# Attention inside a macaron block: packed query and key projections, DMA copies into place, paired score and context banks

**Profile.** One profiled execution on the slowest core, in us unless ns is written; L12 is line 12 of the kernel. 1 busy time (PEld: TensorE's weight loads), 2 busy tenths in 40 slices (PEclk: granted clock), 3 DMA queues, 4 the chain that ended last, 5 costly groups with the idle time before them and its releaser, 6 DMA issues.

```text
span 1063.0 us, 17122 instructions; the slowest of 8 cores (1057.7 to 1063.2 us)
## 1 busy us (share of the span) xinstructions
PE 1012.6 (95%) x6278; PEld 451.5 (42%) x6278; DVE 551.8 (52%) x1013; ACT 549.1 (52%) x838; POOL 188.3 (18%) x186
## 2 busy tenths in 40 slices
PE   3999999999999999899899999999999999999998
PEld 1444444454434444334344444444444444444443
DVE  6568979654555546556378970022120433734523
ACT  2335354267888888778795454333333353341321
POOL 2021423400000002110020136591000000123030
PEclk9999999999999999999899999999999999999999
DMA  9983377643111008460083899974400026041212
GB/s 171 211 216 74 86 145 162 122 99 71 32 25 27 18 9 138 67 105 10 8 259 91 113 136 143 203 145 79 78 3 1 1 40 119 1 119 80 41 80 80
DMA packets 94832, 95.90 MB, mean 90 GB/s; under 512 B 67872, under 2 KB 75168, under 8 KB 93344
## 3 DMA queue, kind: packets, MB, share of 16 engines
q0 software_dynamic: 20256, 52.74, 27.0%
q1 hardware_dynamic: 74496, 42.07, 16.6%
HBM read 91.94 MB, written 16.78 MB: 102 GB/s over the span
## 4 chain that ended last, share of the span: by engine, by line
PE 71%; DVE 16%; DMA 6%; issue 4%; ACT 2%; SPq 1%; POOL 0%; DVEq 0%; ACTq 0%; POOLq 0%
PE ub L932 11%; PE db L1476 10%; PE db L1442 10%; PE sd L1087 7%; PE ct L1132 6%; PE db L381 6%; PE db L355 5%; PE db L369 5%; DMA wv<-wvT 4%; PE ub L942 4%; DVE st L420 3%; PE db L1455 3%; PE ub L984 2%; DVE st L1573 1%; DVE S L1570 1%
## 5 line engine op out<-in xcount | busy, mean ns | idle before, releaser
L1100 ACT ACTIVATE AT<-sd 128x512 bf16<-128x512 f32 (+3 forms) x384 | 170.2, 512 | 11.0 <-PE sd L1087 10.9
L1106 ACT ACTIVATE AT<-sd 128x1024 bf16<-128x1024 f32 (+1 forms) x128 | 124.4, 972 | 57.8 <-PE sd L1087 56.1
L1525 ACT ACTIVATE HM<-db,csts 128x512 bf16<-128x512 f32 x128 | 80.8, 684 | 138.8 <-PE db L1442 138.8
L1476 PE MATMUL db<-HM,f2U 128*128 128x512 bf16 x512 | 120.3, 379 | 2.0 <-ACT HM L1525 2.0
L1442 PE MATMUL db<-P,f1V 128*128 128x512 bf16 x512 | 120.5, 379 | 0.2 <-ACT P L1513 0.2
L1132 PE MATMUL ct<-AT,VA 128*64 128x512 bf16 (+3 forms) x640 | 88.3, 353 | 8.6 <-DVE AT L1114 5.7
L1087 PE MATMUL sd<-Qr,Kr 64*128 64x512 bf16 (+3 forms) x640 | 88.7, 352 | 1.1 <-ACT AT L1106 0.5
L1476 PEld LDWEIGHTS db<-HM,f2U 128*128 128x128 bf16 x512 | 49.9, 98 | 62.9 <-issue 3.7
L1621 DVE CAST P<-db 128x1024 bf16<-128x1024 f32 x4 | 4.9, 1225 | 137.9 <-PE db L1476 137.9
L1442 PEld LDWEIGHTS db<-P,f1V 128*128 128x128 bf16 x512 | 50.0, 98 | 61.0 <-issue 1.2
L932 PE MATMUL ub<-x1T,Wq 128*64 128x512 bf16 x512 | 70.1, 385 | 1.6 <-DVE tta L409 1.6
(11 more groups left out here) (162 smaller groups left out, 1387.0 us busy)
## 6 DMA issues: line engine op xcount, KB each, us to landing
S<-xs POOLq DMA_DIRECT2D x32, 512.0 KB, 12.6
xs<-X SPq DMA_DIRECT2D x4, 2048.0 KB, 9.1
x_out<-S SPq DMA_DIRECT2D x15, 512.0 KB, 2.6
wr<-wrT POOLq DMA_DIRECT2D x4, 1024.0 KB, 18.5
wv<-wvT POOLq DMA_DIRECT2D x4, 1024.0 KB, 26.7
X<-x_in SPq DMA_DIRECT2D x2, 2048.0 KB, 14.6
f1V<-fc1V POOLq DMA_DIRECT2D x16, 256.0 KB, 8.1
f2U<-fc2U POOLq DMA_DIRECT2D x32, 128.0 KB, 6.2
```

What stands on the lines that cost most here:

```text
L1100: m = act.activation(AT[q % 4][:, TB * s + off:TB * (s + 1)], SD[:, b0 + off:b0 + TB], AF.Exp, scale=0.125).then_inc(a_exp, 1)
L1106: act.activation(c3(AT[q % 4])[:, :, off:TB], SD[:, b0:b0 + 2 * TB].rearrange("p (s t) -> p s t", t=TB)[:, :, off:TB], AF.Exp, scale=0.125 ...
L1476: m = pe.matmul(DB[2 + p2 // 2][:, TB * (p2 % 2):TB * (p2 % 2 + 1)], f2U[ic // 8][:, 512 * (ic % 8) + 128 * p2:512 * (ic % 8) + 128 * (p2 ...
L1525: m = act.activation(HM[i % 4][:, TB * e:TB * (e + 1)], DB[job_db[("H", b, i)]][:, TB * e:TB * (e + 1)], AF.Gelu_apprx_tanh, bias=scol("fc ...
```

**Starting point.**

- time, median of 3 runs: 1065.73 us (1065.47 to 1065.78)
- profiled execution: its time, its span: 1065.22 us, 1063.0 us (cores 1057.7 to 1063.2)
- TensorE matmul busy: 1012.6 us (95%)
- VectorE, ScalarE, GpSimd busy: 551.8, 549.1, 188.3 us
- instructions that touch `AT`: from about 240 to 570 us

**Computes.**

```python
def _L0_attn_ref(hidden_states, ...):
    x = _layernorm(hidden_states, ln1_g, ln1_b)
    Q = jnp.einsum('bsd,dhr,hre->bhse', x, q_U, q_V) + q_b[None, :, None, :]
    Pk = jnp.einsum('bsd,dhr->bhsr', x, k_U)
    Pv = jnp.einsum('bsd,dhr->bhsr', x, v_U)
    K = jnp.einsum('bhsr,hrd->bhsd', Pk, k_V) + k_b[None, :, None, :]
    V = jnp.einsum('bhsr,hrd->bhsd', Pv, v_V) + v_b[None, :, None, :]
    scores = jnp.einsum('bhse,bhte->bhst', Q, K) * scale
    scores = jnp.where(causal[None, None], scores, -1000000000.0)
    attn = jax.nn.softmax(scores, axis=-1)
    ctx = jnp.einsum('bhst,bhtd->bhsd', attn, V)
    attn_out = ctx.transpose(0, 2, 1, 3).reshape(B, S, D) @ out_U @ out_V + out_b
    h = hidden_states + attn_out
    x2 = _layernorm(h, ln2_g, ln2_b)
    hmid = jax.nn.gelu(x2 @ fc1_U @ fc1_V + fc1_b, approximate=True)
    return h + hmid @ fc2_U @ fc2_V + fc2_b

x = x + 0.5 * _L0_ffn_ref(_layernorm(x), W_r, W_k, W_v, mu_r, mu_k)
x = x + _L0_attn_ref(_layernorm(x), ...)
x = x + 0.5 * _L0_ffn_ref(_layernorm(x), W_r, W_k, W_v, mu_r, mu_k)
```

**Change tried.**

- Query and key projections are packed: 16 heads x 48 = 768 columns are 6 chunks of 128 (`NM`), no longer 8 padded pairs. Each evicted chunk goes to a staging tile `QS`, and DMAs (`sp_shift`) copy the rows of each head to partition 0 or 64 of one of four tiles `QK`.
- The merging moves to the key side (`Wk` = kU·G), the key bias is added at the eviction by a vector that a DMA puts in order through HBM (`sp_kbias`). The term of the query bias becomes a factor exp(0.125·...) of each value row: a 49th column per head in the value projection, one small exponential (`act_w`) and one multiplication (`dve_w`) for each block of values.
- Scores have 4 banks, two for a tile, for 5 before; each tile has one exponential instruction. Before, 3 tiles of 5 had two.
- Contexts alternate between two banks `CT`, for one before.
- The plan's ratios and due steps, the buffers' places and the order of later weight loads differ; the last weight products `W` are planned with the rest. The merged key weights of the first four pairs are made ahead of the attention phase (12 early units for 5).

```diff
-        kUp[:, p, :, 64 * s:64 * s + RQ] = kU[:, h, :].reshape(CH, 128, RQ).transpose(1, 0, 2)
+    g["qU"] = np.ascontiguousarray(
+        qU.reshape(CH, 128, NM, 128).transpose(1, 2, 0, 3).reshape(128, -1))
...
-    Qr = [at("Qr%d" % i, T, BF16, 24 + 8 * i) for i in range(2)]
-    Kr = [at("Kr%d" % i, T, BF16, 28 + 8 * i) for i in range(2)]
+    QK = [at("QK%d" % i, 2 * T, BF16, (24, 32, 128, 176)[i]) for i in range(4)]
+    QS = [at("QS%d" % j, 2 * TB, BF16, 144 + 2 * j) for j in range(NB)]
...
-        SD = ps.enter_context(nc.psum_tensor("sd", [128, 5 * TB], F32))
-        CT = ps.enter_context(nc.psum_tensor("ct", [128, TB], F32))
+        SD = ps.enter_context(nc.psum_tensor("sd", [128, 4 * TB], F32))
+        CT = [ps.enter_context(nc.psum_tensor("ct%d" % i, [128, TB], F32)) for i in range(2)]
...
-    early = [("G", 0), ("G", 1), ("qb",), ("Wq", 0, 0), ("Wq", 0, 1)]
-    prelude = [("Q", 0, 0), ("K", 0, 0)] + [("V", 0, t) for t in range(4)]
+    early = [("G", 0), ("G", 1), ("kb",), ("cc",)] + [("Wk", p, h) for p in range(4) for h in range(2)]
+    prelude = [("K", 0, 0), ("Q", 0, 0)] + [("V", 0, t) for t in range(4)]
+    RATIO = (1.4, 1.18, 1.15, 1.15, 1.1, 1.09, 1.08, 1.05)
...
+    def chunk_jobs(m):
+        since = (0, 11, STEPS, 2 * STEPS, 3 * STEPS, 4 * STEPS)[m]
+        first = (0, 1, 2, 4, 5, 6)[m]
+        return [(since, step_of(first, j, 0) - 3, (kind, m, j)) for j in range(NB) for kind in "KQ"]
...
-    fill(jobs, 11, STEPS * 7 - 1, lambda g: 1.31 if g < STEPS * 4 else 1.225)
-    fill([(STEPS * 7, STEPS * 8 - 2, ("W", hc, h)) for hc in range(6) for h in range(2)],
-         STEPS * 7, STEPS * 8 - 2, lambda g: 1.12)
+    jobs += [(STEPS * 6 + 10, STEPS * 8 - 2, ("W", hc, h)) for hc in range(6) for h in range(2)]
+    fill(jobs, 11, STEPS * 8 - 2, lambda g: RATIO[g // STEPS])
...
+        elif kind in ("Q", "K"):
+            n, j = u[1], u[2]
+            if n:
+                dve.wait_ge(d_sh[j], 16 * moves(n))
+            if kind == "Q":
+                m = dve.tensor_copy(QS[j][:, 0:TB], bank[:, :])
+            else:
+                if n == 0 and j == 0:
+                    dve.wait_ge(d_kb, 48)
+                m = dve.tensor_scalar(QS[j][:, TB:2 * TB], bank[:, :], kbq[:, n:n + 1], None, ALU.add)
...
+    def act_w(act, g, j):
+        v4 = va4(g, j)[:, :, HQ]
+        act.activation(v4, v4, AF.Exp, scale=0.125)._wait_ge(
+            u_ev, done("V", g, 4 * j + 3)).then_inc(v_w, 1)
+    def dve_w(dve, g, j):
+        v4 = va4(g, j)
+        dve.tensor_tensor(v4[:, :, 0:HQ], v4[:, :, 0:HQ],
+                          v4[:, :, HQ:HQ + 1].to_broadcast([128, 64, HQ]),
+                          ALU.mult)._wait_ge(v_w, 4 * g + j + 1).then_inc(v_sc, 1)
...
-        return (2 * q + s) % 5
-    def split(q):
-        return q % 2 == 1 or q % 5 == 2
+        return (2 * q + s) % 4
...
-            pe.wait_ge(u_ev, max(done("Q", p, j), done("K", p, j)))
+            pe.wait_ge(d_sh[j], 16 * moves((96 * (p + 1) - 1) // 128 + 1))
...
-            pe.wait_ge(a_exp, exps[q - 2, 0])
+            pe.wait_ge(a_exp, q - 1)
...
-                          Kr[p % 2][64 * s:64 * s + 64, 128 * i:128 * (i + 1)],
-                          Qr[p % 2][64 * s:64 * s + 64, TB * j + off:TB * (j + 1)],
+                          QK[p % 4][64 * s:64 * s + RQ, T + 128 * i:T + 128 * (i + 1)],
+                          QK[p % 4][64 * s:64 * s + RQ, TB * j + off:TB * (j + 1)],
...
-            m = pe.matmul(CT[64 * s:64 * s + 64, off:TB],
+            m = pe.matmul(CT[k % 2][64 * s:64 * s + 64, off:TB],
...
+    def sp_shift(sp, n, j):
+        sp.wait_ge(u_ev, max(done("Q", n, j), done("K", n, j)))
...
+        for h, i, r, k in head_rows(n):
+            q0 = 64 * (h % 2) + i
+            sp.dma_start(
+                QK[h // 2 % 4][q0:q0 + k, :].rearrange("p (a t) -> p a t", a=2)[:, :, TB * j:TB * (j + 1)],
+                QS[j][r:r + k, :].rearrange("p (a t) -> p a t", a=2)).then_inc(d_sh[j], 16)
     def sp_phase1(sp):
-        for k in range(32):
-            sp_pack(sp, k)
+        for g in range(STEPS * NP + NORM):
+            for u, i0, i1 in slots[g] if g < STEPS * NP else []:
+                if u[0] == "Q" and i1 == CH:
+                    sp_shift(sp, u[1], u[2])
+            for k in range(32):
+                if last_step[k] + NORM == g:
+                    sp_pack(sp, k)
```

More of the change, by code:

```diff
@@ L19 @@
 HQ = 24
+NM = 6
+VC = 8 * (RQ + 1)
 NP = 8
@@ L130, in prep_host @@
     addb("tri", (q[None, :] >= q[:, None]).astype(np.float32))
-    addb("qb", vec_cols(_f32(inputs["L0_attn_q_b"]).reshape(-1)))
+    addb("kb", vec_cols(kb.reshape(-1)))
+    qbd = np.zeros((128, NH), np.float32)
+    for h in range(NH):
+        qbd[64 * (h % 2):64 * (h % 2) + DH, h] = qb[h]
+    addb("qbd", qbd)
     pad = np.zeros((128, 32 - HQ), np.float32)
-    pad[:, 0] = 1.0
     addb("vpad", pad)
@@ L216, in build_program @@
     halo = [const("halo%d" % i, CH, BF16) for i in range(2)]
-    qbias = const("qbias", NP, F32)
+    kbp, kbq, cc16 = const("kbp", NP, F32), const("kbq", NM, F32), const("cc16", NH, F32)
+    WB = [const("WB%d" % i, CH * 8, BF16) for i in range(2)]
     pbias = const("pbias", 4, F32)
@@ L271, in build_program @@
     zu = [at("zu%d" % i, D, BF16, (192, 194, 172, 174)[i]) for i in range(4)]
[L273 to L277, removed]
+    wk3 = [at("wk3%d" % i, 4 * D, BF16, (128, 152)[i]) for i in range(2)]
+    wr3 = [at("wr3%d" % i, 4 * D, BF16, (120, 104)[i]) for i in range(2)]
+    wv3 = [at("wv3%d" % i, 4 * D, BF16, 64 + 8 * i) for i in range(2)]
+    f3.zT = [at("zTb%d" % i, CH * TB, BF16, (184, 160)[i]) for i in range(2)]
+    f3.XR = [at("XRb%d" % i, CH * TB, BF16, (176, 56)[i]) for i in range(2)]
     f3.XK = at("XKb", CH * TB, BF16, 40)
@@ L327, in build_program @@
     d_tr = [sem("d_tr%d" % i) for i in range(4)]
-    d_qV, d_kV, d_vV, d_vU = sem("d_qV"), sem("d_kV"), sem("d_vV"), sem("d_vU")
-    d_qu = [sem("d_qu%d" % i) for i in range(2)]
-    d_ku = [sem("d_ku%d" % i) for i in range(2)]
+    d_hV = sem("d_hV")
+    d_vU = [sem("d_vU%d" % i) for i in range(2)]
+    d_qU = [sem("d_qU%d" % i) for i in range(3)]
+    d_ku = [sem("d_ku%d" % p) for p in range(4)]
+    d_sh = [sem("d_sh%d" % j) for j in range(NB)]
+    d_kb = sem("d_kb")
     d_oU, d_oV = sem("d_oU"), sem("d_oV")
     d_pk = [sem("d_pk%d" % b) for b in range(NB)]
-    d_s = [sem("d_s%d" % t) for t in range(NT)]
+    d_s = d_ku + d_qU + [sem("d_s%d" % t) for t in range(7, NT)]
+    reloaded = [48 if t < 7 else 16 for t in range(NT)]
     d_acc = [sem("d_acc%d" % b) for b in range(NB)]
@@ L599, in sp_tr, with sp_kbias @@
             sp.dma_start_transpose(dst[:, :, 128 * k:128 * (k + 1)], zt[k][:, :]).then_inc(d_tr[k], 16)
+    def sp_kbias(sp):
+        sp.wait_ge(u_ev, done("kb"))
+        for s in range(2):
+            sp.dma_start(kbs.rearrange("(p s r) -> s r p", s=2, r=RQ)[s],
+                         kbp[64 * s:64 * s + RQ, :],
+                         allow_slow_non_contiguous=True).then_inc(d_kb, 16)
+        sp.wait_ge(d_kb, 32)
+        sp.dma_start(kbq[:, :], kbs.rearrange("(m r) -> r m", r=128),
+                     allow_slow_non_contiguous=True).then_inc(d_kb, 16)
     def sp_spill(sp, b):
@@ L621, in sp_phase0 @@
             sp_tr(sp, "B", b)
-        sp_spill(sp, NB - 1)
+        sp_kbias(sp)
+        sp_shift(sp, 0, 0)
         sp_tr(sp, "B", NB - 1)
@@ L643, in pe_phase0 @@
                 if b == NB - 1:
-                    for u in early[2 * t:2 * t + 2]:
+                    for u in early[3 * t:3 * t + 3]:
                         pe_unit(pe, u)
@@ L760, in dve_phase0 @@
             dve_unit(dve, u)
+        dve_w(dve, 0, 0)
     F0.hz = sem("f0_hz")
@@ L785, in cost @@
     def cost(u):
-        return {"V": 384, "Wq": 512, "A": 512, "ob": 2400, "bo": 3072, "fb": 3200}.get(u[0], 512) + 6.0
+        return {"V": 392, "Wk": 512, "A": 512, "ob": 2400, "bo": 3072, "fb": 3200}.get(u[0], 512) + 6.0
     def room(g, ratio):
@@ L806, in fill @@
                 left -= cost(tail[2])
-            while left > 0:
+            while left > 0 or (cur and due <= g) or any(x[1] <= g for x in long):
                 if cur is None:
@@ L815, in fill @@
                     cur, due, i = x[2], x[1], 0
-                n = min(matmuls(cur) - i, max(1, round(left / cost(cur))))
+                n = matmuls(cur) - i
+                if due > g:
+                    n = min(n, max(1, round(left / cost(cur))))
                 slots[g].append((cur, i, i + n))
@@ L915, in pe_unit @@
                 c = 4 * u[2] + i
-                m = pe.matmul(bank[:, 128 * i:128 * (i + 1)], qUT[p % 2][:, 128 * c:128 * (c + 1)],
+                m = pe.matmul(bank[:, 128 * i:128 * (i + 1)], kUT[p][:, 128 * c:128 * (c + 1)],
                               Gs[:, 128 * p:128 * (p + 1)], start=True, stop=True)
         elif kind in ("Q", "K"):
-            p, j = u[1], u[2]
-            if p == 0 and i0 == 0:
+            n_, j = u[1], u[2]
```

(160 more changed lines are left out.)

201 lines of the change are left out of this document (103 added, 98 removed).

**Outcome.** Run time went up by 3.4%.

The kernel after the change takes 1098.8 us (median of 4 runs), against 1065.8 us before; the ratio of the means is 1.0337, 95% interval 1.0261 to 1.0412. One of the four runs took 1111.5 us, with two cores of one die at a lower clock (0.953 and 0.958); without it the ratio is 1.031.

A forecast was written before the change was run, and what follows sets the result against it. Attention was taken as bound by TensorE (about 295 us after the change) with ScalarE close (287), lasting 311 us: about 19 us won, plus 1 to 2 for the context bank. So 1065.7 - 21 = about 1045 us, range 1033 to 1058.

The forecast's parts named there:

- What the projections save: Query and key projections in the attention stage: six chunks replace eight, removing a quarter of 139.7 us of TensorE, 34.9 us.
- Nearly all of it on the path: Attention stage: nearly all of the 34.9 us saved would shorten the kernel, since TensorE has no slack there.
- the first pair: First pair of heads in the attention stage, with its projections: an estimated 43 us after the change.
- the phase before: Attention stage before the change: taken to last from about 240 to 570 us, some 330 us, with TensorE setting its pace.
- its own 311 us: Attention stage after the change: 268 us for seven pairs plus 43 for the first, about 19 us won of 35.
- The steady part: Seven of eight pairs in the attention stage: 268 us, from 7 x 36 / 0.94.
- the 94%: Share of time ScalarE spent in exponentials near the stage's end, 9.43 of 10 us, assumed for seven of eight pairs.
- an estimate of 287: ScalarE's exponentials in the attention stage: one instruction per tile brings them from 294.6 to an estimated 287 us.
- The second context bank: Contexts in the attention stage: the wait for the first bank's transpose falls away, gaining 1 to 2 us.
- The rival: Attention stage: row copies land after scores want them, costing 48 us, ending near 1080 us; slower was given 0.09.

**Why the prediction was wrong.**

The prediction was 1045 us, faster; the kernel took 1098.8. The main cause of the loss is the start of the attention phase: the second pair of heads (pair 1) begins at 305.0 us, for 271.4 before, 33.6 us later, of the 34.6 us between the two profiled spans. Two smaller costs, 13.3 us through the banks in pairs 1 to 7 and 10.5 us in the output projection and MLP, consumed what the smaller projections gave. With four edits at the start (key bias and its copies left out, early units spread more evenly, the scaling column filled later, a burst of weight loads held back), the old banks, and one MLP load left out, the kernel took 1066.9 us, ratio 0.9997 (0.9986 to 1.0008): the losses that these edits touch are as large as the whole difference. Of the 33.6 us at the start, the four edits brought back 11.9 (pair 1 at 293.1 us); measured against two other profiles in which all up to pair 1 is as the change left it, and pair 1 begins at 309.1 and 312.2 us, it is 16.0 and 19.1. The rest stayed, and its cause is not shown by any run.

- **What the projections save was right.** The forecast removed a quarter, 34.9 us; their busy time fell by 29.6 us, and the count from 1024 to 768. "Nearly all of it on the path" was not: in pairs 1 to 7 some 298 fewer matmuls run (836 before, 538 after; in concurrent twos at 0.22 us some 33 us), and that stretch shortened by 9.5 us, by 22.8 with the old banks.
- **The step that failed first: the start had no term.** The sum began at an unchanged first exponential and gave the first pair an estimated 43 us, though it had taken 50.8 before. It also took the phase before as 330 us, from about 240 us, where the first exponential is at 220.6 and the phase lasts 50.8 + 297.8 = 348.6; with that length its own 311 us would have meant a gain of 37.6 us and not 19, still further off. Measured: the first exponential 18.4 us later, the first pair 66.0 us. What the diff adds there was read and not priced: three copies that put the key bias in order in 4-byte pieces, a value-weight load that VectorE now waits for ahead of the last feed-forward gating, three early units behind the first gate tile for two banks, so that TensorE waited 4.9 us for an eviction, and a burst of loads beside the first copies into place. Without the three copies (and the key bias) the value weights landed in 11.1 us for 24.2, and the kernel took 1092.8 us. With all four edits at the start, and the MLP load one place later, it took 1082.9 us. The pauses cost twice, for TensorE worked some 27 us of this stretch at the lower clock, for 3 us before.
- **The steady part was mis-sized.** Seven pairs were put at 268 us, from the 94% that ScalarE reached at the end of the phase; they took 288.3, with ScalarE busy 233.7 us of it, 81%. The exponentials were no tighter than thought (267.3 us in all, for an estimate of 287). What was missed is what the fifth score bank and the split exponentials did: with four banks and one exponential for a tile, the second score tile of a step often waits for an exponential (43 waits, 14.6 us in these pairs, for 5 waits, 2.5 us with the banks of before). In a step that waits, the stretch from scores to projection takes 0.88 us for 0.53, and half of that does not show as idle. With the banks of before these pairs took 275.0 us, with ScalarE busy 88% of it: 94% was not reached there either. The Trainium skill, TensorEngine Tiling (Array Packing), section Key Properties, has it that a change of tiling mode drains the engine. The trace agrees in kind: the projection starts some 0.31 us after the last score matmuls, whose tiling differs, where its own twos follow each other at 0.22; but this is so in both kernels and is not what the four banks cost.
- **The end had no term.** The diff shows the second quarter of the MLP's first weights leaving the attention phase for the output projection, where the transposes run. Moving it by one place shortened that stretch from 504.5 to 501.3 us and won nothing that the ratio shows (1.0301, 1.0283 to 1.0320); leaving it out brought that stretch to 493.9 us, for 494.0 before, and the kernel to 1093.5 us.
- **The second context bank was right.** The one wait of 2.4 us for the transpose of the single bank is gone after the change and came back, 2.3 us, with the old banks.
- **The rival was in part right about the place, not about the size.** Copies that land after the scores want them were priced at 48 us; after the change TensorE waits once for them, 2.9 us. They held it 11.4 us when the key bias copies were gone and the burst of loads remained, and 6.2 and 7.9 us in the two kernels with all four edits at the start, so it is a cost that the others hid. All of these waits are in the first pair; pairs 1 to 7 show none after the change.

Left open: with the start eased, pair 1 still begins 22.5 us later than before (293.9 us for 271.4), about what pairs 1 to 7 then gain. The rows say where these 22.5 us lie, and no run shows why. TensorE is idle 17.2 us for 6.6, so 10.6 are idle time, with 7.9 us of waits for the copies of rows into place, which the kernel before does not have. The other 11.9 are longer busy time: 8.5 in the query and key projections (32.1 us for 23.6, of which 42 more matmuls ahead of pair 1, 768 - 538 for 1024 - 836, are some 4.6 us at 0.22 us for two), and some 2.2 by which the last gate matmuls of the feed-forward begin later in this profile (173.1 us for 170.9). The clock is 0.95 and 0.94 in the two stretches for 0.97 and 1.00, some 14 us at the lower level for 3; an estimate from this, half of the 11 us more, puts some 5 of the 11.9 us down to it.

**What to carry to other kernels.**

When a change removes work in the steady part of a stage, price the stage's two ends as well: each load it adds or moves, what runs beside it, and which engine waits for it in order, ahead of work for someone else. Memory freed in one place is taken in another, and a weight load that loses its early place lands in the next stage's critical transfers. A fifth buffer and an instruction split in two, which let the producer be half a tile ahead, can be worth more than saving instructions on the consumer (here 13.3 us); look at both engines' waits, not at the busy share of one.

**What the runs showed of the hardware.**

- Two copies of 1.5 KB each in 4-byte pieces, issued by 192.5 us, let the next, which waits for both, go at 206.5 us. Meanwhile a 784 KB load took 24.2 us, which takes 11.1 without them. All cores agree: 16.4 to 28.8 us in the four kernels that have the copies, 7.5 to 11.6 in the three without. The Trainium skill, DMA: Bandwidth & Descriptors, section Rules for kernel authors, says that a non-contiguous last dimension becomes one descriptor per element; the trace agrees in kind, with a DMA share of 1.27 at 15 GB/s between 200 and 204 us, for 1.09 at 137 GB/s without the copies.
- A bulk load of 1 MB beside DMA transposes delays these and so TensorE: 9.6 us of waits with the load, 7.5 with it one place later, 1.6 without.
- Half of the cost of a broken pair of matmuls does not show as idle: 0.17 us of idle in a step that is 0.35 us longer, and 6.5 us of idle in the 13.3 us that pairs 1 to 7 lost through the banks.
